# The last step's products in a new order, and three operations of steps 1 and 2 in new places

**Profiler page.** One profiled execution on the slowest core, in us unless ns is written; L12 is line 12 of the kernel. 1 busy time (PEld: TensorE's weight loads), 2 busy tenths in 40 slices (PEclk: granted clock), 3 DMA queues, 4 the chain that ended last, 5 costly groups with the idle time before them and its releaser, 6 DMA issues.

```text
span 158.0 us, 4344 instructions
## 1 busy us (share of the span) xinstructions
PE 149.6 (95%) x1382; PEld 87.8 (56%) x1382; DVE 124.0 (78%) x306; ACT 113.2 (72%) x304; POOL 82.7 (52%) x124
## 2 busy tenths in 40 slices
PE   6999999998999999999999999999999999999930
PEld 2788888554646555455555555455556565554500
DVE  6887899998685969695976968696969878695674
ACT  3895797857689686887868695968868686836360
POOL 3516638566648574738282756648382837433330
PEclk9999999999999999999999999999999999999995
DMA  5969207226070260706143342607071623021213
GB/s 156 325 114 355 78 8 234 75 100 210 21 270 8 73 222 4 273 13 218 64 175 114 133 149 93 189 11 271 0 242 40 202 85 134 19 93 42 90 45 135
DMA packets 12299, 20.07 MB, mean 127 GB/s; under 512 B 1817, under 2 KB 3034, under 8 KB 12282
## 3 DMA queue, kind: packets, MB, share of 16 engines
q1 hardware_dynamic: 10746, 18.03, 33.1%
q0 software_dynamic: 960, 0.92, 2.5%
q10 hardware_dynamic: 576, 0.92, 1.8%
HBM read 11.21 MB, written 8.65 MB: 126 GB/s over the span
## 4 chain that ended last, share of the span: by engine, by line
PE 82%; DVE 12%; issue 2%; ACT 1%; DVEq 0%
PE z_ps L1209 8%; PE z_ps L1211 8%; PE z_ps L1203 8%; PE hz_ps L1203 7%; PE hz_ps L1209 7%; PE hz_ps L1211 7%; PE m_ps L1249 5%; PE hz_ps L1108 4%; PE m_ps L1251 4%; PE m_ps L1250 4%; PE hu_ps L1238 4%; PE hu_ps L1237 4%; PE hu_ps L1236 4%; PE hu_ps L1108 3%; DVE w_lo L893 2%
## 5 line engine op out<-in xcount | busy, mean ns | idle before, releaser
L492 POOL TENSOR_TENSOR resid<-z_sb,x_sb 128x512 f32<-128x512 f32 x32 | 41.5, 1300 | 49.5 <-DVE x_lo L940 37.8
L446 POOL DMA_INDIRECT mix<-mix_table,index_now x26 | 25.4, 978 | 7.9 <-issue 6.8
L1209 PE MATMUL z_ps<-w_lo,ht_hi 128*128 128x512 f16 (+1 forms) x64 | 24.5, 382 | 0.0
L1211 PE MATMUL z_ps<-w_hi,ht_lo 128*128 128x512 f16 (+1 forms) x64 | 24.4, 381 | 0.0
L1203 PE MATMUL z_ps<-w_hi,ht_hi 128*128 128x512 f16 (+1 forms) x64 | 24.4, 381 | 0.0
L629 ACT ACTIVATE z_squares<-z_sb 128x512 f32<-128x512 f32 x32 | 20.2, 632 | 4.3 <-DVE z_sb L956 2.2
L1211 PE MATMUL hz_ps<-w_hi,ht_lo 128*128 128x512 f16 (+1 forms) x60 | 22.8, 380 | 0.0
L1203 PE MATMUL hz_ps<-w_hi,ht_hi 128*128 128x512 f16 (+1 forms) x60 | 22.8, 380 | 0.0
L1209 PE MATMUL hz_ps<-w_lo,ht_hi 128*128 128x512 f16 (+1 forms) x60 | 22.8, 380 | 0.0
L994 DVE SCALAR_TENSOR_TENSOR out_sb<-m_ps,gam,resid 128x512 f32<-128x512 f32 x31 | 22.1, 742 | 0.0
L555 ACT CAST ht_hi<-hz_ps 128x512 f16<-128x512 f32 x13 | 7.6, 586 | 18.1 <-PE hz_ps L1108 18.1
(11 more groups left out here) (164 smaller groups left out, 305.8 us busy)
## 6 DMA issues: line engine op xcount, KB each, us to landing
x_sb<-in_x SPq DMA_DIRECT2D x32, 256.0 KB, 3.1
out<-out_sb SPq DMA_DIRECT2D x31, 256.0 KB, 2.1
w_raw<-in_w_t ACTq DMA_DIRECT2D x3, 256.0 KB, 3.2
mix<-mix_table,index_now POOLq DMA_INDIRECT x26, 3.3
w_raw<-in_w_t SPq DMA_DIRECT2D x1, 256.0 KB, 5.6
a_raw<-in_a_t SPq DMA_DIRECT2D x1, 256.0 KB, 5.8
bias_all<-in_bias SPq DMA_DIRECT2D x1, 256.0 KB, 4.7
b_raw<-in_b_lora SPq DMA_DIRECT2D x1, 256.0 KB, 4.9
```

The costliest lines, as they stand in the source:

```text
L446: nc.gpsimd.indirect_dma_start(out=mix16[par][j][:, :, :, :].rearrange("p h n c -> p (h n c)"), out_offset=None, in_=table16, in_offset=ba ...
L492: nc.gpsimd.tensor_tensor(resid[par][j][:, :], z_sb[j][:, :], x_sb[q][j][:, :], ALU.add)\
L1209: nc.tensor.matmul(z_ps[j], h_hi[:, k, rows_j], wt_lo[:, k, :], start=False, stop=False)
L1211: last = nc.tensor.matmul(z_ps[j], h_lo[:, k, rows_j], wt_hi[:, k, :], start=False, stop=(k == K - 1))
```

**Old kernel.**

| what | value |
|---|---|
| time, median of 3 (lowest to highest) | 159.98 us (159.89 to 162.33) |
| the profiled execution, and its span in the profile | 159.83 us, 158.0 us |
| TensorE busy, share of the span | 149.6 us, 95% |
| VectorE busy | 124.0 us, 78% |
| ScalarE busy | 113.2 us, 72% |
| GpSimd busy | 82.7 us, 52% |
| mean granted clock of TensorE | 0.986 |
| chain that ended last: TensorE, VectorE, ScalarE, issue | 82%, 12%, 1%, 2% |

**Reference program.**

```python
W = weights[condition]                        # one 32 x 32 matrix for each of the 128 batches
h = einsum('bct,bcd->bdt', x, W)              # x: 128 x 32 x 512, mixed over the channels
z = einsum('bsd,od->bso', h, W_ffn) + b       # 512 -> 512
u = einsum('bsd,edr->ebsr', h, A)             # 8 experts of rank 16
m = einsum('ebsr,ero,e->bso', u, B, p_scores)
gamma = minimum(0.5 * norm(z) / (norm(m) + 1e-6), 1.0)   # norms over the 512 outputs of a row
out = x + z + gamma * m
```

**Patch.** In the last step, u's product is put between the two halves (by chunks of the summed dimension) of the first z, both m come next, and the second z comes last, as two halves of its columns in two PSUM banks, each with its own bias, square and residual. ScalarE squares both m and takes both of their roots in one operation ahead of the first z; the two half sums of the second z are added by the bias operand of its root. In step 1 GpSimd's second residual waits for VectorE's spread operations; in step 2 the first of two gathers is put ahead of the cast of the sums, and VectorE makes the low part of B ahead of the first bias instead of behind the first output. Declarations of tiles and semaphores are cut.

```diff
...
@@ -495,12 +502,15 @@
                 if has_after_next and mix_half(s):
                     for j in range(TILES):
                         pool.wait_ge(mix16_in[par][j], 16 * gathers16(quad, q))
+                def first_gather16(j):
+                    if isinstance(s, int) and s == FIRST_MIX16 - 1:
+                        pool.wait_ge(table16_in, 16 * spots)
+                        gather16(1 - par, j, index_now[1 - par][j][:, 0:1])
+
+                first_gather16(0)
                 if has_next and in_half(s + 1) and not ahead(s):
                     cast_sums(s)
-                if isinstance(s, int) and s == FIRST_MIX16 - 1:
-                    pool.wait_ge(table16_in, 16 * spots)
-                    for j in range(TILES):
-                        gather16(1 - par, j, index_now[1 - par][j][:, 0:1])
+                first_gather16(1)
                 for j in range(TILES):
                     if has_next and not mix_half(s + 1):
                         spread_next(s, par, j)
@@ -508,6 +518,15 @@
                         take_index(s + 2, par, j)
                 if has_next and mix_half(s + 1):
                     pool.wait_ge(x16_lo_done[TILES - 1], s - (FIRST_MIX16 - 2))
+                if not has_next:
+                    residual(0)
+                    pool.wait_ge(out_done[1], s - 1)
+                    pool.wait_ge(x_in[q][1], 16 * quad + 16)
+                    for h in range(2):
+                        pool.wait_ge(z_half_biased[h], 1)
+                        nc.gpsimd.tensor_tensor(resid[par][1][:, halves[h]], z_sb[1][:, halves[h]],
+                                                x_sb[q][1][:, halves[h]], ALU.add).then_inc(last_resid_done, 1)
+                    return
                 residual(0)
                 if has_after_next:
                     for j in range(TILES):
@@ -520,6 +539,8 @@
                         cast_sums(s + 1)
                         for j in range(TILES):
                             gather16(par, j, index_now[par][j][:, 0:1])
+                if isinstance(s, int) and s == FIRST_MIX16 - 2:
+                    pool.wait_ge(spread_lo_done, spots)
                 residual(1)
                 if isinstance(s, int) and s == FIRST_AHEAD - 1:
                     cast_sums(s + 1)
@@ -668,6 +689,14 @@
                         square_x(0, 2)
                 if not has_next or ahead(s):
                     split_u()
+                if not has_next:
+                    act.wait_ge(root_done, s)
+                    for j in range(TILES):
+                        square_m(j)
+                    for j in range(TILES):
+                        act.wait_ge(m_squared[j], s + 1)
+                    act.wait_ge(gam_open_done, s)
+                    roots(1, slice(0, TILES))
                 square_z(0)
                 if has_next and ahead(s):
                     if has_after_next:
@@ -682,7 +711,6 @@
                     square_x(0, 2)
                 if not has_next:
                     act.wait_ge(z_squared[0], s + 1)
-                    act.wait_ge(gam_open_done, s)
                     roots(0, slice(0, 1))
                 if isinstance(s, int) and s == 0:
                     split_b()
@@ -709,13 +737,16 @@
                     all_roots()
                 else:
 
-                    for j in range(TILES):
-                        square_m(j)
-                        act.wait_ge(m_squared[j], s + 1)
-                        roots(1, slice(j, j + 1))
-                    square_z(1)
-                    act.wait_ge(z_squared[1], s + 1)
-                    roots(0, slice(1, 2))
+                    for h in range(2):
+                        act.wait_ge(z_half_biased[h], 1)
+                        if h == 0:
+                            act.wait_ge(z_squared[1], s)
+                        nc.scalar.activation(z_squares[1][:, halves[h]], z_sb[1][:, halves[h]], ACT.Square,
+                                             accum_out=half_sums[:, h:h + 1]).then_inc(z_half_squared[h], 1)
+                    for h in range(2):
+                        act.wait_ge(z_half_squared[h], 1)
+                    nc.scalar.activation(last_root[:, :], half_sums[:, 1:2], ACT.Sqrt, bias=half_sums[:, 0:1])\
+                        .then_inc(last_root_done, 1)
 
             quads(act, step)
             act.wait_ge(last_half_done[1], 1)
@@ -1004,16 +1035,17 @@
                     dve.wait_ge(root_done, s)
                     recip_m(was, every, 1)
                     gamma(was, every, 1)
+                if isinstance(s, int) and s == 2:
+                    split_b16()
                 if has_next and ahead(s):
                     split_x(0)
-                add_bias(0)
+                if has_next:
+                    add_bias(0)
                 if first:
                     scale_b()
                     sum_a()
                 if was is not None and not (has_next and ahead(s)):
                     output(was, 0)
-                if isinstance(s, int) and s == 2:
-                    split_b16()
                 if has_next and in_half(s + 1) and not ahead(s):
                     next_scales(s, next_q)
                 if has_next and was is not None and not ahead(s):
@@ -1059,17 +1092,32 @@
                     if first:
                         split_a16()
                 else:
+                    def last_bias(h):
+                        frm = z_ps[1][:, halves[0]] if h == 0 else \
+                            hz_ps[:, 0, halves[1]]
+                        dve.wait_ge(z_half_done[h], 1)
+                        nc.vector.scalar_tensor_tensor(out=z_sb[1][:, halves[h]], in0=frm,
+                                                       scalar=back[par][:, 0, 1:2], in1=bias_all[:, halves[h]],
+                                                       op0=ALU.mult, op1=ALU.add).then_inc(z_half_biased[h], 1)
+
+                    dve.wait_ge(root_done, s + 1)
+                    recip_m(s, every, 1)
+                    dve.wait_ge(z_squared[1], s)
+                    dve.wait_ge(resid_done[1], s)
+                    last_bias(0)
                     dve.wait_ge(root_done, s + 2)
-                    recip_m(s, slice(0, 1), 1)
-                    add_bias(1)
-                    dve.wait_ge(root_done, s + 3)
-                    recip_m(s, slice(1, 2), 2)
                     gamma(s, slice(0, 1), 1)
+                    last_bias(1)
                     output(s, 0)
-                    dve.wait_ge(root_done, s + 4)
-                    gamma(s, slice(1, 2), 2)
+                    dve.wait_ge(last_root_done, 1)
+                    nc.vector.scalar_tensor_tensor(out=gam_open[:, 1:2], in0=last_root[:, :], scalar=CLAMP,
+                                                   in1=m_recip[:, 1:2], op0=ALU.mult, op1=ALU.mult)\
+                        .then_inc(gam_open_done, 1)
+                    dve.wait_ge(gam_open_done, s + 2)
+                    nc.vector.tensor_tensor(gam[:, 1:2], gam_open[:, 1:2], back[par][:, 1, 1:2], ALU.min)\
+                        .then_inc(gam_done, 1)
                     dve.wait_ge(gam_done, s + 2)
-                    dve.wait_ge(resid_done[1], s + 1)
+                    dve.wait_ge(last_resid_done, 2)
                     dve.wait_ge(stored[1], 16 * s)
                     for h in range(2):
                         nc.vector.scalar_tensor_tensor(out=out_sb[1][:, halves[h]], in0=m_ps[1][:, halves[h]],
@@ -1259,10 +1307,29 @@
                     else:
                         mix_channels(j, s + 1, next_quad, next_q)
 
+                def last_product_z():
+
+                    wait_freed(pe, z_biased[1], s)
+                    pe.wait_ge(ht_hi_done[0], s + 1)
+                    pe.wait_ge(ht_lo_done[0], s + 1)
+                    rows_1 = slice(P, 2 * P)
+                    for h, to in enumerate((z_ps[1][:, halves[0]],
+                                            hz_ps[:, 0, halves[1]])):
+                        for k in range(K):
+                            nc.tensor.matmul(to, h_hi[:, k, rows_1], wt_hi[:, k, halves[h]],
+                                             start=(k == 0), stop=False)
+                            nc.tensor.matmul(to, h_hi[:, k, rows_1], wt_lo[:, k, halves[h]],
+                                             start=False, stop=False)
+                            last = nc.tensor.matmul(to, h_lo[:, k, rows_1], wt_hi[:, k, halves[h]],
+                                                    start=False, stop=(k == K - 1))
+                        last.then_inc(z_half_done[h], 1)
+
                 if isinstance(s, int) and s == 0:
                     first_product_z()
+                elif has_next:
+                    product_z(0)
                 else:
-                    product_z(0)
+                    product_z(0, range(K // 2))
                 product_u()
                 if has_next:
                     product_z(1)
@@ -1277,10 +1344,10 @@
                     product_m(1)
```

(11 more changed lines are left out.)

**Effect.** New time over old: 0.9896, so faster.

The changed kernel takes 158.27 us (median of 21 runs, 157.93 to 160.18) against 159.98 us before (median of 21, 159.58 to 162.33). The ratio is 0.9896, with a 95% interval of 0.9864 to 0.9927: about 1% faster.

What follows compares the result with a forecast made beforehand. The prediction took VectorE to bound steps 1 and 2, then TensorE until about 151 us, then a tail of ScalarE, VectorE and one store. Sum: 159.98 - 0.44 - 1.1 = 158.4 us, range 157.7 to 159.5.

Steps and rivals of the forecast that it cites:

- 1.1 was forecast: Last step: gamma follows the last root at once, so the output halves begin near 153.75 instead of 154.85 us.
- 0.44 was: Steps 1 and 2: TensorE's wait for the second part of the split x, 0.44 us, is the most to win.
- the last root would end as before: Last step: last square and root end near 153.2 us; half square saves some 0.25, bias may start 0.3 later.
- VectorE would win about 1 us in steps 1 and 2: Steps 1 and 2: with the residual behind the spread operations, about 1 us less on VectorE; only TensorE's 0.44 us counts.
- the new place of B's low part: Steps 1 and 2: the prediction called it a later place, costing nothing on the path.
- the early gather costs nothing on the path: Steps 1 and 2: putting the gather early was to cost nothing on the path.
- way to slower: Moved residuals block VectorE at W's low part in step 2 and both tail gammas, some 0.5 us each: 161 us.
- TensorE's columns stay the same: Last step: TensorE keeps its columns, so its last product again ends near 151.4 us.

**Why the prediction was right, and where two of its terms were off.**

**The time.** Forecast were 158.4 us, within 157.7 to 159.5; 158.27 us was measured. Two terms were off, in opposite directions. The last step, from its first z matmul to the two output halves, gave 1.62 us where 1.1 was forecast; steps 1 and 2 gave 0.27 us where 0.44 was. By the traces the two gains make 1.89 us, the forecast's sum is 1.54, and the medians differ by 1.71; that the forecast came within 0.13 us of the median is partly luck.

**The main cause.** The largest part of the gain is that VectorE's small gamma operation (128 x 1) of the first tile no longer stands still behind GpSimd's residual of the second. Before, the residual ran from 152.29 to 153.56 us, and the gamma operation, begun at 152.46, ended with it at 153.58: 1.12 us. With nothing changed in the old kernel but that residual cut to one column, the operation took 0.14 us and the output halves began 0.99 us earlier. In the changed kernel m and its roots come early enough for this gamma to be done, at 151.39 us in 0.16 us, ahead of the residuals. Both tensors that gamma reads are in SBUF. The Trainium skill, SBUF — State Buffer, section "Who interferes with whom", says that a VectorE instruction with two SBUF inputs contends with a GpSimd instruction that reads SBUF, and that the order of issue decides which of the two blocks. The traces agree: the residual began first, and twice the gamma operation ended within 0.02 us of the residual's end. The bias of the last z's second half, whose first input is in PSUM, began at 152.16 us beside a running residual (151.60 to 152.33) and took 0.48 us, as the first half's did at 150.95 without one.

The other 0.63 us of the last step's gain are read from the traces: 0.39 us by which the last root ends earlier, and 0.25 us since the first tile's output no longer stands between that root and its gamma. From the root's end to the output halves it is 0.67 us in the old kernel with the residual cut, and 0.42 us in the changed one.

**The forecast that the last root would end as before** (the half square saving 0.25 us, the bias 0.3 us late) is the step that failed in the last step. The second half's bias was not late. It began at 152.16 us, right behind the last matmul, since the gamma ahead of it was over before the first half's residual began at 151.60 us. It also took 0.48 us where the whole bias had taken 0.75, a saving that the forecast left out. Counted from the start of the last step the root ended after 9.43 us instead of 9.82. With the second z in one piece again, all else as changed, the output halves began 0.57 us later: 0.30 us of that is the longer bias and square, 0.27 us the whole residual that blocks the last gamma. So of the 1.62 us the new order of the products carries 1.05 and the column halves 0.57.

**The forecast that VectorE would win about 1 us in steps 1 and 2, of which only TensorE's idle time counts,** was right in its size: the two spread operations fell from 1.68 to 0.60 us once the residual waited for them. The wait in the list, 0.44 us, is gone, and the mixing matmuls start 0.31 us behind the last z matmul ahead of them instead of 0.82, 0.51 us won. But the forecast took the new place of B's low part for a later one that costs nothing. It is an earlier one, and by the traces it is what hands the gain on: the first bias of step 2 starts 2.99 us behind that step's first z matmul before and 3.01 us after, because B's low part, 0.75 us, now stands ahead of it. What got shorter is the stretch from that bias to the second part of the split x, for which the mixing matmuls had waited: 3.13 us before, 2.71 us after. Neither of the two moves was tried without the other.

**The forecast that the early gather costs nothing on the path** was wrong. The cast of the sums stands behind the gather in GpSimd's queue. The gather waited for the table and then took 1.51 us, so the cast came at 34.09 us, and TensorE, which needs the cast for the bound's small matmul in the middle of z, stood 0.24 us. With the gathers put back behind the cast, and all else of the change kept, the stretch from the first z matmul of step 2 to that of the last step got 0.24 us shorter (113.83 instead of 114.07 us), the full 0.51 us less than before the change, and the kernel took 157.65 us. So the early place of the gather held back nearly half of this gain. The length of its issue has a part in that: before the change the same issue took 1.03 us. With that length the cast would have come some 0.48 us earlier, more than the 0.24 us that TensorE stood (an estimate from these lengths).

**The forecast's way to slower,** the moved residuals blocking W's low part and both gammas in the last step, did not come: W's low part took 0.74 us, though the residual began beside it at 30.38 us, and both gammas 0.16 us.

**The forecast that TensorE's columns stay the same** held: from the first z matmul of the last step to the end of its last product it is 7.95 us before and 7.98 after, although the last z is now twice as many matmuls of half the width.

**What to carry to other kernels.**

Look in the tail, and in any stretch that VectorE bounds, for VectorE operations that take many times their usual length, and see what GpSimd does in that time: if the long operation ends with GpSimd's, move one of them or cut GpSimd's into pieces. Before an operation is put ahead in an engine's queue, ask what stands behind it there and who waits for that: the 0.24 us that TensorE lost in the middle of a product stood in the list of waits without the engine that caused it, and showed plainly only in the distance between two starts. And ask what fills the time that a shorter operation gives back: here it reached TensorE with another operation moved into it. To price a change in a span whose start scatters, measure between two instructions that both kernels have.

**What the runs showed of the hardware that was not expected.**

A blocked operation loses what is left of the one that blocks it, however small it is: 128 x 1 elements took 1.12 us beside a residual, 0.43 us where only the residual's end was left, and 0.14 to 0.16 us alone. The two spread operations of 128 x 128 lost about as much, 1.08 us. The issue of the first gather on GpSimd took 1.48 to 1.51 us in the three kernels where it began beside the operation of VectorE that makes B's low part, and 1.02 or 1.03 us in the four where it did not; that VectorE causes the longer issue was not tried.
